# Bank of one cross exponential and the order of the self maxima in a decoder layer

### What does this kernel compute?

```python
x = x + self_attention(layernorm(x))     # 16 heads of 16 channels, rotary q and k, window of 64
x = x + cross_attention(layernorm(x), ctx, mask)
    # the channels of x, 128 x 256, are the target: dot = q k / sqrt(8), 16 heads of 8
    # masked dot; softmax(dot) * mask; times v
x = x + experts(layernorm(x))            # sigmoid scores, top 2 of 8, silu(x w1) * (x w3) @ w2, plus shared
```

### What was edited?

Two things change. In the middle bodies the first batch's exponential 4 has its scores in pair 2 of banks in place of pair 1, so its wait is for maximum 6 of JOBS in place of maximum 7; exponential 6, on pair 1, now waits for maximum 7, and the turn of the second batch's maxima, which is in bank 6, waits for exponential 4. In second_batch the eight self maxima are scored in the first six steps in place of one in each of eight; their turn on TensorE moves from after the last step into step 7 of ten, and its copy on ScalarE from behind exponential 7 to ahead of it.

```diff
 JOBS = (("exp", 0, 0), ("max", 4, 1), ("exp", 1, 2), ("max", 5, 0), ("exp", 2, 1), ("max", 6, 2), ("exp", 3, 0),
-        ("max", 7, 1), ("exp", 4, 1), ("exp", 5, 0), ("exp", 6, 1), ("exp", 7, 0))
+        ("max", 7, 1), ("exp", 4, 2), ("exp", 5, 0), ("exp", 6, 1), ("exp", 7, 0))
+SELF_EARLY = ((0, 1), (2,), (3, 4), (5,), (6,), (7,), (), (), (), ())
...
             def cross_turn_max(i, a):
                 pe.wait_ge(mparts2_ready, 2 * i + a + 1)
+                if a == 1 and 0 < i < PAIRS - 1:
+                    pe.wait_ge(exp2, 16 * i + 5)
...
                 elif u < 5 and u != 1:
-                    pe.wait_ge(max2_done, 16 * i + (13, 14, 16)[u - 2])
+                    pe.wait_ge(max2_done, 16 * i + 11 + u)
+                elif u == 6:
+                    pe.wait_ge(max2_done, 16 * i + 16)
                 elif u > 4:
                     pe.wait_ge(exp2, 16 * i + u - 1)
...
                     if u < U:
                         cross_exp_scores(i, 1, u, u % 2)
-                    if has_next and u < 8:
-                        self_max_scores(s, u)
+                    if has_next:
+                        for c in SELF_EARLY[u]:
+                            self_max_scores(s, c)
                     if u >= 2:
                         cross_values(i, 1, (u - 2) // 2, u % 2)
...
-                if has_next:
-                    self_turn_max(s)
+                    if has_next and u == 7:
+                        self_turn_max(s)
...
                 for u in range(U):
                     exponential(i, 1, u, u % 2)
-                if has_next:
-                    self_turn_max(i + 2)
+                    if has_next and u == 6:
+                        self_turn_max(i + 2)
```

### What does the profiler show before the change?

One profiled execution on the slowest core, in us unless ns is written; L12 is line 12 of the kernel. 1 busy time (PEld: TensorE's weight loads), 2 busy tenths in 40 slices (PEclk: granted clock), 3 DMA queues, 4 the chain that ended last, 5 costly groups with the idle time before them and its releaser, 6 DMA issues.

```text
span 364.4 us, 6878 instructions
## 1 busy us (share of the span) xinstructions
PE 307.5 (84%) x2586; PEld 201.5 (55%) x2606; DVE 243.4 (67%) x525; ACT 148.0 (41%) x247; POOL 104.7 (29%) x132
## 2 busy tenths in 40 slices
PE   1956887788678988989979789999789889998996
PEld 1744554654333455768624336786234667756995
DVE  5666837569765558868764756668766886453675
ACT  2031471244536543522276433212576344455221
POOL 5474340431512032345400300345002212221332
PEclk9998999999968999999999969999999999999999
DMA  8175843473447100284500000442200002000000
GB/s 234 33 170 168 206 102 58 116 291 88 121 131 212 51 5 0 60 210 129 155 34 4 3 0 2 142 122 56 62 4 0 4 3 58 20 0 16 3 15 16
DMA packets 31485, 28.29 MB, mean 78 GB/s; under 512 B 5948, under 2 KB 29212, under 8 KB 31324
## 3 DMA queue, kind: packets, MB, share of 16 engines
q1 hardware_dynamic: 28902, 26.83, 26.4%
q10 hardware_dynamic: 2550, 1.02, 1.2%
HBM read 13.63 MB, written 1.33 MB: 41 GB/s over the span
## 4 chain that ended last, share of the span: by engine, by line
PE 61%; DVE 17%; ACT 8%; DMA 5%; issue 5%; POOL 2%; SPq 2%; DVEq 0%; POOLq 0%; ACTq 0%
PE ps L1014 15%; PE ps L1055 8%; PE ps L929 8%; DVE max L1922 6%; PE ps L907 4%; PE ps L670 4%; ACT prob L1379 4%; PE ps L864 4%; PE ps L755 2%; PE ps L742 2%; PE ps L714 2%; PE ps L789 2%; DMA stack_q<-mT 2%; PE ps L738 2%; PE ps L710 1%
## 5 line engine op out<-in xcount | busy, mean ns | idle before, releaser
L1922 DVE TENSOR_REDUCE max<-ps 128x4 f32<-128x1024 f32 x64 | 77.3, 1219 | 20.9 <-PE ps L864 20.8
L1379 ACT ACTIVATE prob<-ps 128x1024 f32<-128x1024 f32 x64 | 64.4, 1026 | 40.1 <-PE ps L907 39.6
L1014 PE MATMUL ps<-xn1T,w_sb 128*128 128x128 f32 (+1 forms) x432 | 72.9, 312 | 2.8 <-DVE u L1988 2.2
L1014 PEld LDWEIGHTS ps<-xn1T,w_sb 128*128 128x128 f32 x432 | 63.6, 191 | 10.7 <-DVE u L1988 4.0
L1650 POOL TENSOR_TENSOR u_times_u<-u 128x128 f32<-128x128 f32 (+1 forms) x54 | 31.2, 580 | 86.5 <-DVE u L1988 59.5
L1055 PE MATMUL ps<-w_sb,hT 128*128 128x256 f32 x144 | 42.2, 400 | 2.0 <-DVE hT L1997 2.0
L929 PE MATMUL ps<-prob,v 128*32 128x256 f32 x512 | 39.7, 401 | 2.1 <-ACT prob L1379 1.8
L1415 ACT ACTIVATE tanh_u<-u 128x128 f32<-128x128 f32 (+1 forms) x54 | 18.4, 344 | 45.1 <-DVE u L1988 42.3
L1851 DVE TENSOR_REDUCE max<-ps 128x4 f32<-128x512 f32 x32 | 21.4, 686 | 18.2 <-PE ps L714 17.9
L1352 ACT ACTIVATE prob<-ps 128x512 f32<-128x512 f32 x32 | 19.0, 598 | 33.4 <-PE ps L742 33.4
L1988 DVE TENSOR_TENSOR u<-ps,g_bc 128x256 f32<-128x256 f32 (+1 forms) x48 | 24.4, 508 | 12.0 <-PE ps L1014 6.0
(11 more groups left out here) (157 smaller groups left out, 442.5 us busy)
## 6 DMA issues: line engine op xcount, KB each, us to landing
stack_q<-parts SPq DMA_DIRECT2D x18, 128.0 KB, 2.4
stack_1q<-parts SPq DMA_DIRECT2D x18, 128.0 KB, 2.6
stack_1k<-parts SPq DMA_DIRECT2D x18, 128.0 KB, 2.4
g_bc<-d_gates SPq DMA_DIRECT2D x8, 256.0 KB, 5.3
stack_k<-parts SPq DMA_DIRECT2D x15, 128.0 KB, 2.5
stack_0k<-parts SPq DMA_DIRECT2D x12, 128.0 KB, 2.9
stack_0q<-parts SPq DMA_DIRECT2D x12, 128.0 KB, 2.5
w_sb<-in_w SPq DMA_DIRECT2D x1, 1536.0 KB, 7.3
```

Source lines behind the costliest of these rows:

```text
L1014: mm = pe.matmul(to[:, w, :], w13_sb[:, e, k, w, :], xn3T[:, k, cols], start=(k == 0), stop=(k == KT - 1))
L1379: act.activation(prob[:, 2 * (u % 4):2 * (u % 4) + 2, :], ps[:, bank:bank + 2, :], ACT.Exp).then_inc(exp2, 1)
L1922: v.tensor_reduce(max2[:, a].rearrange("p t (j u) -> p j t u", j=2)[:, :, :, u], ps[:, bank:bank + 2, :].rearrange("p j (t s) -> p j t s", ...
```

### What were the times without the change?

| what | value |
|---|---|
| time, median of 3 runs | 364.78 us (364.67 to 369.71) |
| profiled execution: its time, its span | 366.02 us, 364.4 us |
| TensorE (PE) busy | 307.5 us, 84% |
| VectorE (DVE) busy | 243.4 us, 67% |
| ScalarE (ACT) busy | 148.0 us, 41% |
| GpSimd (POOL) busy | 104.7 us, 29% |
| chain that ended last | PE 61%, DVE 17%, ACT 8%, DMA 5%, issue 5% |

### Faster or slower?

Change in run time: -0.86%.

The changed kernel takes 364.25 us (median of 20 runs, 362.52 to 368.2). The kernel before, now with 20 runs, takes 367.69 us; the 364.78 us told above is the median of the first three of these and lies near their lower end. The ratio after to before is 0.9914, with a 95% interval of 0.9892 to 0.9935: 0.86% of 367.69 us is 3.2 us gained (2.4 to 4.0). The ratio is estimated from fast runs alone (a run over 1.5% above the fastest of its kernel counts as slow, here the one of 368.2 us), so it is not the quotient of the two medians.

The account below looks back on a forecast made before the run. The prediction took TensorE to set the pace, apart from a few waits on VectorE, ScalarE and DMA. It summed 0.7 + 0.9 + 0.2 - 1.3 = 0.5 us gained to 364.3 us, between 362.4 and 366.2 us.

Parts of the forecast that it names:

- The bank: Before exponential 4's scores in both middle bodies: most of TensorE's 1.34 us wait goes, gaining 0.7 us and 0.9 us.
- one reading wrong: In body 1, the second batch was taken to start when the DMA of its maxima lands, at 193.29.
- capped: In body 1, the second batch's maxima parts are ready only at 188.58; their turn comes hardly over 0.75 us sooner.
- The stall of TensorE behind a later exponential 7: At the second batches' ends, the last value matmuls end 1.8 us later; about 1.3 us is lost at body 1's start.
- Body 2's start: At body 2's first self scores, the 1.59 us DMA wait hides the later exponential 7; 0.2 us stays as gain.
- The way to the other side: At both boundaries the stall counts in full, VectorE's later maxima holding body 2: 3.2 us against 1.6 us gain, giving 366.4 us.

### Why the time came out at 364.3 us and the gain did not

**The main cause** of the measured 3.2 us (ratio 0.9914, 0.9892 to 0.9935) is the bank of exponential 4: with its scores on the third pair of banks, TensorE's wait before them fell from 1.34 to 0.21 us in both middle bodies. With this part alone the kernel is 2.3 us faster than before (ratio 0.9937, 0.9900 to 0.9975), and the two stages (stretches between the same two instructions) that hold the wait are 0.90 and 0.91 us shorter in its trace. The likely second cause is TensorE's clock at the start of body 2: the stage there went from a mean granted clock of 0.74 of full speed to 1.00 and is 1.70 us shorter in the traces. With the old order of the self maxima kept, the bank moved, and seven filling matmuls put into TensorE's wait for the DMA at body 2's start, the ratio is 0.9899 (0.9856 to 0.9942). That is as much as the whole change, but its interval overlaps that of the bank alone, so the times don't show the second cause apart from the first.

- **The time itself.** The forecast was 364.3 us and 364.25 us came out, but from another start: it was counted from 364.78 us, the median of three runs, and 20 runs of the kernel before gave 367.69 us. That the time was met is luck: a start 2.9 us too low and a gain 2.7 us too small cancelled. The forecast gain of 0.5 us was six times too small.
- **The bank, forecast 0.7 us in body 1 and 0.9 us in body 2: held in size, with one reading wrong.** The stages gave 0.85 and 0.92 us. The gain in body 1 was capped, as forecast, by the parts of the second batch's maxima: they ended at 189.14, and their turn came at 189.19, 0.75 us sooner in its stage. But the second batch did not start when their DMA landed, as the forecast read it. In both traces the chain of work leads from ScalarE's exponentials 6 and 7 through 16 value matmuls (from 192.29 before, from 191.84 after) straight to the second batch's scores, and no DMA is on it.
- **The stall of TensorE behind a later exponential 7, forecast as a loss of 1.3 us at body 1's start: held.** TensorE waits 1.37 us for it, and the stage is 1.06 us longer (14.72 us against 13.66 us). With ScalarE's copy put back behind that exponential, and the rest as in the change, the stage was 13.44 us.
- **Body 2's start, forecast at 0.2 us gained: the step that failed.** From the second batch of body 1 to body 2's first self scores the gain was 0.70 us: the last value matmuls came 1.50 us later in the stage, not 1.8 us, and from them to the self scores it took 2.27 us in place of 4.47 us. And the sum stopped there, with no term for TensorE's clock: it took the 1.59 us of waiting for the DMA as a loss of its own length only. In the kernel before, TensorE was busy for 0.52 and 0.00 of the 2 us ahead, its granted clock fell to one half, and the next stage, from the self scores to the turn of the experts' tokens, took 12.98 us at a mean clock of 0.74 of full speed. In the changed kernel that stage takes 11.28 us at 1.00. The missing term is 1.70 us in these two traces, more than three times the whole forecast. Without it the sum of the stages is 0.85 + 0.92 + 0.70 - 1.06 = 1.4 us.
- **Is the clock's fall due to the idle TensorE?** Two pairs of traces and the means speak for it. With seven matmuls in the wait, and nothing else changed, the stage took 10.89 us at full clock; with the bank moved alone, which keeps the wait, its mean clock was 0.86 and it took 12.05 us. The mean clock over all runs is 0.966 and 0.967 for the two kernels with an idle wait over 1.5 us, 0.969 for the one with a wait of 0.66 us (ScalarE's copy put back), and 0.973 to 0.975 for the four without an idle DMA wait there. One idle wait is not the whole of it: with the order changed alone TensorE was busy for 0.00 of the microsecond from 207, in a wait of 1.37 us, and the clock stayed full. The Trainium skill (TensorE: Matmul & The Clock Gate, section What's actually happening) puts it so that "the default state is throttled, and activity releases the throttle"; the trace of the kernel before agrees, with 0.50 of full speed behind the idle wait and 0.85 in the microsecond from 216, behind one in which TensorE was busy throughout.
- **What the clock is worth in time** is known less well: the filling matmuls alone gave 0.9 us (ratio 0.9975, 0.9939 to 1.0011), less than the 2.1 us by which the stage is shorter in the traces (12.98 to 10.89 us), and falls differ in length (mean clock of this stage 0.74 and 0.86 in the two traces that have one).
- **What stays open** is the order of the self maxima by itself. Its stages promise 1.07 us lost, 0.70 us and 1.71 us gained, but with the order changed alone the ratio was 1.0006 (0.9973 to 1.0040). So the runs don't rule out that the bank is the whole gain.
- **The way to the other side**, a stall that counts in full at both boundaries and holds VectorE up in body 2, did not come: VectorE's maxima were later there, and cost at most the 0.4 us by which the stage (11.28 us) exceeds that of the kernel with filling matmuls (10.89 us). The 3.2 us that were counted for it have no working: twice the stall's own 1.8 us would be 3.6 us.

### What carries over to other kernels?

When a change takes away or shortens an idle stretch of TensorE, read the granted clock of the stage behind it before summing: a wait of 1.6 us cost up to 2.1 us more after it ended, in the traces. When each reduction frees banks for the next scores, look for the bank that is free one reduction sooner; and when a copy is moved ahead of an activation on one engine's queue, count the wait for what the copy needs as a delay of that activation. Take the base from enough runs: here the median of three lay 2.9 us below that of twenty, more than any term of the forecast.

### What did the hardware show that was not expected?

- The clock fell behind a wait of only 1.54 us (with the bank moved alone) and 1.59 us (in the kernel before), in both kernels with TensorE busy for 0.61 of the microsecond from 206, ahead of the wait. It stayed full behind 1.37 us of waiting for an exponential in the changed kernel, and behind 0.66 us of waiting for the DMA with the copy put back.
- Work whose results are thrown away kept it up: with seven matmuls of 128 x 512 (1.67 us) in the wait the next stage took 10.89 us in place of 12.98 us in the traces, with the wait for the same DMA still there.
- The same program's mean granted clock varies from run to run: 0.965 to 0.991 in the 20 runs of the changed kernel, with times from 362.52 to 368.2 us. In the traces the 14 us from 100 to 114, where the program is the same, ran at 0.63 in the kernel before and at 0.88 in the changed one.
